# A fused attention and expert kernel: the first tile's operands shared between three engines, two stores moved, and the last and second expert slots' weights prepared elsewhere and earlier

## The chip, the core and the metric

One NeuronCore of a Trainium2 chip runs the whole program. The metric is the device time of one execution in microseconds (us). The engines are called PE (TensorE), DVE (VectorE), ACT (ScalarE), POOL (GpSimd) and SP (SyncE). SP issues most transfers; POOL issues the indirect ones.

## What is computed

The inputs are `x` (4, 512, 512), a context of the same shape, and weights. All is fp32.

```python
x = x + gamma * cross_attention(layernorm(x), ctx, ctx)      # 8 heads of 64 rows; tokens lie on the last axis
n = layernorm(x)                                             # 2048 rows of 512
shared = (silu(n @ sw_gate) * (n @ sw_up)) @ sw_down         # inner size 1408
probs  = softmax(n @ router_w.T); top 2 of 8 experts, weights normalized
routed = sum over the two experts of w * (silu(n @ w_gate[e]) * (n @ w_up[e])) @ w_down[e]   # inner size 352
out = x + routed + sigmoid(n @ shared_gate_w) * shared
```

Each fp32 operand `a` is split into `hi`, `a` rounded to the type fp32r, and `lo = a - hi`. A product is then three matmuls: hi*hi, hi*lo and lo*hi. Making a pair takes a copy and, after it, a subtraction that needs the copy.

## The kernel before

The program has three stages. The order of the instructions on each engine is written out by hand, and engines meet at semaphores only.

**Stage 1, attention (0 to about 250 us).** It goes over NT = 16 tiles of 128 rows (two heads each). `step(i)` on every engine holds work of several tiles: scores of tile i and i + 1, transposed probabilities of tile i - 1, and so on. POOL's steps begin at -1 with `queries(0)` (`xn`, the normed rows, L525), `keys_hi(0)` (`kh`, L542), `queries_hi(0)` (`qh`, L531), `queries_lo(0)` (`ql`, L536) and `keys_lo(0)` (`kl`, L546). PE's `scores(t, par, c)` (L1249) waits for `ql_done` and `kl_done`, then multiplies a chunk of 128 columns in three terms: qh with kh, qh with kl, ql with kh. Each product is two matmuls of 64 rows side by side. DVE takes the maxima (L953), ACT the exponentials (L701). At the start SP issues `x` and context tiles 0 and 1, `x` tile 2, then `small_ones` (`gamma`, the router's rows, two stores of zeros to rows past the end, and the store of `meta`, a table of 39 x 128 slots with 8 bytes each, filled with empty slots), and then `x` tile 3.

**Stage 2, the shared expert (to about 602 us).** It takes NB = 4 blocks of 512 rows; over each go SC = 11 chunks of the inner size, in `gate_up` and `down`. SP loads the weight chunks during block 0, then waits for `d_wl`, calls `load_rows(0)`, `load_block(2, 0)`, `store_out(0)` and so on. DVE makes the routing tables beside the products. POOL scatters row numbers into the table of slots. In the last block SP loads the eight experts' weights into `wex` where the shared weights are dead; the last three experts' loads go out after `store_out(3)`, at about 605 us.

**Stage 3, routed experts.** It runs over SLOTS = 39 slots of 128 rows. Slot s belongs to one expert. For a slot, POOL gathers its rows (`gather`, L647); PE transposes them (`rows3`, L1412), forms gate (bank from `wg3`) and up (from `wu3`) products (`gate_or_up`, L1471 to L1473), transposes the hidden rows (`hidden_T`, L1482) and multiplies by the down weights (`down3`, L1495 to L1497, from `wd3`: two full row chunks and a tail of 96 rows). ACT makes the hi parts (`rows_hi`, `gate_hi` L842, `up_hi`, `down_hi` L877), applies Silu (`silu3`, L868) and scales the result (`weigh`, L882). DVE makes the lo parts (`gate_lo` L1157, `up_lo` L1192, `down_lo` L1197, `hidden_T_lo` L1187) and the product of gate and up (`hidden3`, L1183). POOL splits the 96-row tail (`down_tail`, L666 and L668) and adds the result to `out` in memory (`scatter`, L658). `wg3`, `wu3` and `wd3` exist once each. So the next slot's weights are written into them as soon as the present slot's product with them has ended. PE's order in slot s: `rows3(s+2)`, gate of s+1, `hidden_T(s)`, up of s+1, `down3(s)`. `scatter(s)` first waits for the landing of `scatter(s-1)`, then for `a_y`.

Of the kernel before, what the change touches and what calls it, by code (L numbers as in the profile page):

```python
# [5 lines left out]
ALU = mybir.AluOpType  # L6
# [11 lines left out]
def xattn_moe_kernel(nc, x, ctx_in, gamma, router_w, w_gate, w_up, w_down, sw_gate, sw_up, sw_down, shared_gate_w, out):  # L18
# [54 lines left out]
    with ctx:  # L73
# [183 lines left out]
        d_r, a_r, e_r = sem("d_r"), sem("a_r"), sem("e_r")  # L257
        st_meta0, st_meta = sem("st_meta0"), sem("st_meta")
# [77 lines left out]
        def _(sp):  # L336
# [42 lines left out]
            def small_ones():  # L379
                sp.dma_start(gam[:, :], gamma.partition_broadcast(P)).then_inc(ld_small, 16)  # L380
                sp.dma_start(rg[0:E, :], router_w).then_inc(ld_small, 16)
                sp.dma_start(rg[E:NR, :], shared_gate_w.rearrange("(a h) -> a h", a=1)).then_inc(ld_small, 16)
                sp.wait_ge(g_zero, 1)
                sp.dma_start(out[T:T + P, :], zrow[:, :]).then_inc(st_pad, 16)
                sp.dma_start(xn_d[T:T + P, :], zrow[:, :]).then_inc(st_pad, 16)
                sp.wait_ge(g_const, N_CONST)
# [28 lines left out]
            load_values(1)  # L415
            load_x(2)
            small_ones()
# [21 lines left out]
            load_rows(0)  # L439
            load_block(2, 0)  # L440
# [42 lines left out]
        def _(g):  # L483
# [38 lines left out]
            def queries(t):  # L522

                g.wait_ge(g_nmr[0], t + 1)
                gp.tensor_scalar(xn[:, :], xb[t % NX][:, :], rstd[:, 0, t % 2, :], nmr[:, 0, t % 2, :], ALU.mult, ALU.add).then_inc(g_xn, 1)  # L525
# [7 lines left out]
            def queries_lo(t):  # L533

                g.wait_ge(g_qh, t + 1)
# [8 lines left out]
            def keys_lo(t):  # L544
                g.wait_ge(g_kh, t + 1)
# [43 lines left out]
            def step(i):  # L589
                if there(i + 1):  # L590
                    queries(i + 1)
                    keys_hi(i + 1)
                    queries_hi(i + 1)
# [8 lines left out]
                if there(i + 1):  # L602
# [58 lines left out]
            def down_tail(s, e):  # L661
                after(g, e_d3, s)
                if s < E:
                    g.wait_ge(ld_ex[s], 64)
                c = slice((IC - 1) * H, IC * H)
                gp.tensor_copy(wd3[0:IR, 0, c], wex[0:IR, e, 2 * W3 + (IC - 1) * H:EW]).then_inc(g_wh, 1)  # L666
                g.wait_ge(g_wh, s + 1)
                gp.tensor_tensor(wd3[0:IR, 1, c], wex[0:IR, e, 2 * W3 + (IC - 1) * H:EW], wd3[0:IR, 0, c].bitcast(F32), ALU.subtract).then_inc(g_wd, 1)  # L668
# [19 lines left out]
        def _(act):  # L688
# [42 lines left out]

            def weights_hi(c):
# [8 lines left out]
            def step(i):  # L741
                if there(i - 1):
# [131 lines left out]

            def down_hi(s, e):
# [17 lines left out]
            rows_hi(1, 1)  # L893
            silu3(0, 0)
            gate_hi(1, e1)
            up_hi(1, e1)

            def slot(s, i, j, e1, e2):
# [14 lines left out]
                if not last_slots(s, 1):  # L913
                    down_hi(s + 1, e1)
                weigh(s, 2 * i + j // 2, j)
# [4 lines left out]
        def _(dve):  # L920
# [54 lines left out]

            def weights_lo(c):
# [561 lines left out]
```

## Time and profile before

| | |
|---|---|
| median of 3 runs | 883.13 us (881.38 to 884.84) |
| the profiled execution | 884.11 us, of it 882.3 in the span from first to last instruction |
| PE / DVE / ACT / POOL busy | 851.3 / 565.9 / 502.3 / 451.4 us (96 / 64 / 57 / 51%) |
| chain that ended last | PE 94%, POOL 2%, DVE, ACT and issue 1% each |
| mean granted clock of PE | 0.990 |
| bytes moved | 81.24 MB, 92 GB/s on average |

Busy shares are of the span. The chain is followed back from the last instruction, at each step to what released it. A wait is booked to the operation that came last. PE's granted clock is given as a share of 2.4 GHz. All times in the trace count from the first instruction.

### The profile page before, as it was taken

How to read it: one execution, taken by the hardware profiler on the slowest of the kernel's cores; microseconds unless marked ns; L12 is line 12 of the kernel's file. 1: busy time of each engine (PE TensorE's matmuls, PEld its weight loads, DVE VectorE, ACT ScalarE, POOL GpSimd, SP SyncE). 2: the span in 40 equal slices, each digit the busy share in tenths (PEclk: the TensorE clock that was granted, in tenths of full speed). 3: DMA queues.
4: the chain of work that ended last, by engine and by line, in shares of the span. 5: the costliest groups of instructions: out<-in, count | busy, mean ns of one | idle time of the engine just before them, and what ended most of it. 6: DMA issues, size and time to landing. Idle time of an engine off the chain costs nothing.

```text
span 882.3 us, 13764 instructions
## 1 busy us (share of the span) xinstructions
PE 851.3 (96%) x4624; PEld 710.1 (80%) x4624; DVE 565.9 (64%) x817; ACT 502.3 (57%) x860; POOL 451.4 (51%) x434
## 2 busy tenths in 40 slices
PE   4999999999999999999999999999999999999993
PEld 3677777777788888888888888888999999999992
DVE  4899999999656414321212121117999999999991
ACT  3899999999754211211112111115888888888881
POOL 6567888876700000153330000002899999999983
PEclk9999999999999999999999999999999999999996
DMA  9214443321353212000320023547643444443442
GB/s 113 68 63 132 132 150 100 121 83 73 132 167 108 81 50 96 1 0 16 130 22 6 0 96 103 192 156 272 200 93 72 82 86 71 77 89 72 74 70 36
DMA packets 63237, 81.24 MB, mean 92 GB/s; under 512 B 15370, under 2 KB 34826, under 8 KB 63187
## 3 DMA queue, kind: packets, MB, share of 16 engines
q1 hardware_dynamic: 53426, 60.14, 22.1%
q0 software_dynamic: 9760, 20.49, 13.0%
q8 instruction: 25, 0.41, 0.2%
q14 instruction: 26, 0.20, 0.1%
HBM read 53.01 MB, written 27.60 MB: 91 GB/s over the span
## 4 chain that ended last, share of the span: by engine, by line
PE 94%; POOL 2%; DVE 1%; issue 1%; ACT 1%; DMA 0%; POOLq 0%; DVEq 0%; ACTq 0%
PE scores L1390 9%; PE scores L1388 9%; PE scores L1389 9%; PE scores L1249 7%; PE bank L1258 6%; PE bank L1402 5%; PE bank L1404 5%; PE bank L1403 5%; PE bank L1272 4%; PE bank L1496 3%; PE bank L1497 3%; PE bank L1495 3%; PE bank L1274 3%; PE scores L1471 3%; PE scores L1473 3%; PE scores L1472 3%
## 5 line engine op out<-in xcount | busy, mean ns | idle before, releaser
L1041 DVE TENSOR_TENSOR sg<-scores,sg 128x512 f32<-128x512 f32 x44 | 30.4, 692 | 200.9 <-PE scores L1390 200.8
L1388 PE MATMUL scores<-x_hl,wsp 128*128 128x512 f32 x352 | 137.2, 390 | 0.0
L1390 PE MATMUL scores<-x_hl,wsp 128*128 128x512 f32 x352 | 137.0, 389 | 0.0
L1389 PE MATMUL scores<-x_hl,wsp 128*128 128x512 f32 x352 | 136.9, 389 | 0.0
L632 POOL DMA_INDIRECT slot_rows<-msrc,posi x32 | 35.0, 1094 | 171.3 <-PE scores L1390 164.9
L647 POOL DMA_INDIRECT xg<-x_normed_rows,meta x39 | 40.3, 1034 | 160.5 <-PE scores L1412 141.9
L789 ACT ACTIVATE sg<-scores 128x512 f32<-128x512 f32 x44 | 26.3, 598 | 158.5 <-PE scores L1390 158.5
L701 ACT ACTIVATE pb<-scores,negmax 128x512 f32<-128x512 f32 x128 | 88.1, 694 | 12.8 <-DVE negmax L953 12.8
L796 ACT ACTIVATE hh<-sg 128x512 fp32r<-128x512 f32 x44 | 27.8, 631 | 114.7 <-DVE sg L1041 100.0
L963 DVE TENSOR_TENSOR ptl<-bank,pth 128x512 fp32r<-128x512 f32 x128 | 87.1, 682 | 8.4 <-ACT pth L707 8.0
L707 ACT ACTIVATE pth<-bank 128x512 fp32r<-128x512 f32 x128 | 76.7, 600 | 12.2 <-PE bank L1258 11.1
L953 DVE TENSOR_REDUCE negmax<-scores 128x2 f32<-128x1024 f32 x64 | 77.5, 1212 | 6.0 <-PE scores L1249 6.0
L668 POOL TENSOR_TENSOR wd<-wex,wd 96x512 fp32r<-96x512 f32 x39 | 79.7, 2043 | 3.3
L1258 PEld LDWEIGHTS bank<-ident,pb 128*128 128x128 f32 x512 | 61.2, 142 | 23.9 <-issue 9.8
L1258 PE MATMUL bank<-ident,pb 128*128 128x128 f32 x512 | 79.7, 280 | 0.2 <-DVE ptl L963 0.2
L1390 PEld LDWEIGHTS scores<-x_hl,wsp 128*128 128x128 f32 x352 | 66.1, 188 | 13.8
L1389 PEld LDWEIGHTS scores<-x_hl,wsp 128*128 128x128 f32 x352 | 66.1, 188 | 13.7
L1388 PEld LDWEIGHTS scores<-x_hl,wsp 128*128 128x128 f32 x352 | 66.1, 188 | 13.5
L1157 DVE TENSOR_TENSOR wg<-wex,wg 128x1408 fp32r<-128x1408 f32 x39 | 64.0, 1642 | 12.4 <-ACT wg L842 12.4
L658 POOL DMA_INDIRECT out<-y,meta x39 | 64.9, 1664 | 12.9 <-issue 5.8
L1402 PE MATMUL bank<-wsp,hh 128*128 128x512 f32 x176 | 68.8, 391 | 0.8 <-DVE tot_s L1111 0.6
L1404 PE MATMUL bank<-wsp,hl 128*128 128x512 f32 x176 | 68.5, 389 | 0.0
(177 smaller groups left out, 2231.2 us busy)
## 6 DMA issues: line engine op xcount, KB each, us to landing
wex<-in_L_ffn_w_gate SPq DMA_DIRECT2D x8, 704.0 KB, 4.5
wex<-in_L_ffn_w_up SPq DMA_DIRECT2D x8, 704.0 KB, 6.3
xb<-in_x SPq DMA_DIRECT2D x16, 256.0 KB, 2.8
cn<-in_ctx SPq DMA_DIRECT2D x16, 256.0 KB, 2.9
x_rows<-xb SPq DMA_DIRECT2D x16, 256.0 KB, 2.1
x_normed_rows<-x2n SPq DMA_DIRECT2D x16, 256.0 KB, 2.0
x_normed_transposed<-x2T SPq DMA_DIRECT2D x16, 256.0 KB, 2.0
x_hl<-x_normed_transposed SPq DMA_DIRECT2D x4, 1024.0 KB, 5.4
```

The costliest lines, as they stand in the source:

```text
L658: g.indirect_dma_start(out=out, out_offset=bass.IndirectOffsetOnAxis(ap=meta[:, s, 0:1], axis=0), in_=y3[s % 2][:, :], in_offset=None, com ...
L668: gp.tensor_tensor(wd3[0:IR, 1, c], wex[0:IR, e, 2 * W3 + (IC - 1) * H:EW], wd3[0:IR, 0, c].bitcast(F32), ALU.subtract).then_inc(g_wd, 1)
L701: sc.activation(pb[t % 2][s][:, c, :], bSS[c % 2][:, s, :], ACT.Exp, bias=negmax[:, c, s:s + 1], scale=1.0, accum_out=rsum[:, c, s:s + 1]) ...
L707: sc.activation(pth[n % 4][:, :], bT[P_BANK[n]][:, :], ACT.Copy).then_inc(a_pth, 1)
L953: ve.tensor_reduce(negmax[:, c, :], bSS[c % 2][:, :, :], AX_X, ALU.max, negate=True).then_inc(d_max, 1)
L963: ve.tensor_tensor(ptl[n % 4][:, :], bT[P_BANK[n]][:, :], pth[n % 4][:, :].bitcast(F32), ALU.subtract).then_inc(d_ptl, 1)
L1258: ins = te.transpose(bT[P_BANK[n]][:, q * P:(q + 1) * P], pb[par][s][:, q, c * P:(c + 1) * P], ident[:, :])
L1388: te.matmul(bk[:, :], hi, xhi, start=(h == 0), stop=False)
L1389: te.matmul(bk[:, :], hi, xlo, start=False, stop=False)
L1390: ins = te.matmul(bk[:, :], lo, xhi, start=False, stop=(h == HC - 1))
L1402: te.matmul(bY[tt][:, :], th, hi, start=(c == 0), stop=False)
L1404: ins = te.matmul(bY[tt][:, :], tl, hi, start=False, stop=(c == SC - 1))
```

## The change

There are four parts.

1. The first tile's operands no longer come from POOL alone. DVE makes `kh` and `kl` (`first_keys`) ahead of the second tile's norm, and `ql` (`first_queries_lo`) behind it; ACT makes `qh` (`first_queries_hi`); POOL keeps `xn`. PE's first chunk waits for `a_q0` and `kl_done`, and for `ql_done` only ahead of the third term. POOL's second `xn` waits for the first `ql`.
2. `small_ones` keeps the three small loads and goes ahead of `x` tile 2. The two stores of zeros (`pads`) move to SP's step 2, the empty table (`empty_slots`) to behind `load_rows(0)`.
3. In the last slot (38) the down weights go into `wg3` and their tail into `wu3`, which no later product uses. They wait for the last gate and up product instead of the last use of `wd3`. PE transposes the last hidden rows ahead of the last column group of slot 37's `down3`. ACT's `weigh` of slot 37 comes behind its copy of the last hidden rows.
4. ACT's and DVE's splitting of the second slot's gate weights comes ahead of the first slot's Silu and gate-up product.

```diff
+                if i == 2:
+                    pads()
...
             load_values(1)
+            small_ones()
             load_x(2)
-            small_ones()
...
             load_rows(0)
+            empty_slots()
             load_block(2, 0)
...
             def down_tail(s, e):
-                after(g, e_d3, s)
+                if s < SLOTS - 1:
+                    after(g, e_d3, s)
...
+                w, c = wd3, slice((IC - 1) * H, IC * H)
+                if s == SLOTS - 1:
+                    g.wait_ge(e_u3, SLOTS)
+                    w, c = wu3, slice(0, H)
...
+            def first_queries_hi():
+                act.wait_ge(g_xn, 1)
+                sc.activation(qh[0][:, :], xn[:, :], ACT.Copy).then_inc(a_q0, 1)
...
+            def last_down_hi(e):
+                act.wait_ge(e_g3, SLOTS)
+                sc.activation(wg3[:, 0, 0:2 * H], wex[:, e, 2 * W3:2 * W3 + 2 * H], ACT.Copy).then_inc(a_wd, 1)
...
             rows_hi(1, 1)
+            gate_hi(1, e1)
             silu3(0, 0)
-            gate_hi(1, e1)
...
+            def first_keys():
+                dve.wait_ge(ld_cn[0], 16)
+                ve.tensor_copy(kh[0][:, :], cn[0][:, :]).then_inc(d_k0, 1)
+                dve.wait_ge(d_k0, 1)
+                ve.tensor_tensor(kl[0][:, :], cn[0][:, :], kh[0][:, :].bitcast(F32), ALU.subtract).then_inc(kl_done, 1)
+            def first_queries_lo():
+                dve.wait_ge(a_q0, 1)
+                ve.tensor_tensor(ql[0][:, :], xn[:, :], qh[0][:, :].bitcast(F32), ALU.subtract).then_inc(ql_done, 1)
...
             def step(i):
+                if i == -1:
+                    first_keys()
                 if there(i + 2):
                     first_norm(i + 2)
+                if i == -1:
+                    first_queries_lo()
...
+            def last_down_lo(e):
+                dve.wait_ge(a_wd, SLOTS)
+                ve.tensor_tensor(wg3[:, 1, 0:2 * H], wex[:, e, 2 * W3:2 * W3 + 2 * H],
+                                 wg3[:, 0, 0:2 * H].bitcast(F32), ALU.subtract).then_inc(d_wd, 1)
...
             rows_lo(1, 1)
+            gate_lo(1, e1)
             hidden3(0, 0)
-            gate_lo(1, e1)
...
                 if c == 0:
-                    pe.wait_ge(ql_done, t + 1)
+                    if isinstance(t, int) and t == 0:
+                        pe.wait_ge(a_q0, 1)
+                    else:
+                        pe.wait_ge(ql_done, t + 1)
                     pe.wait_ge(kl_done, t + 1)
...
+                    if isinstance(t, int) and t == 0 and c == 0 and n == 2:
+                        pe.wait_ge(ql_done, 1)
...
                     if c == IC - 1:
                         pe.wait_ge(g_wd, s + 1)
-                    hi, lo = (wd3[0:n, a, c * H:(c + 1) * H] for a in range(2))
+                        w, at = tail
+                        if isinstance(s, int) and s == SLOTS - 2:
+                            hidden_T(s + 1, j + 1)
+                    hi, lo = (w[0:n, a, at:at + H] for a in range(2))
```

## Rows read from the trace of the kernel before

**Rows 1.** The page's chain that ended last, share of the span by engine.

```profile
PE 94%; POOL 2%; DVE 1%; issue 1%; ACT 1%; DMA 0%; POOLq 0%; DVEq 0%; ACTq 0%
```

**Rows 2.** PE's waits: who for whom, us in total, times, longest.

```profile
PE bank L1495 <- DVE hT L1187: 3.5, 1, 3.5
PE bank L1471 <- DVE wg L1157: 1.7, 1, 1.7
```

**Rows 3.** Timeline of the start: start us, us, engine, line [idle before, releaser].

```profile
5.38 0.26 POOL L519 TENSOR_SCALAR nmr<-aggr,rstd 128x1 f32<-128x1 f32 x1
5.75 0.77 POOL L525 TENSOR_SCALAR xn<-xb,rstd,nmr 128x512 f32<-128x512 f32 x1
...
7.02 0.69 DVE L926 BATCH_NORM_STATS2 stats<-xb 128x6 f32<-128x512 f32 x1 [2.48 <-DMA xb<-in_x]
...
8.94 1.26 POOL L546 TENSOR_TENSOR kl<-cn,kh 128x512 fp32r<-128x512 f32 x1
...
10.35 0.80 PE L1249 MATMUL scores<-kh,qh 64*128 64x512 f32 x2 [10.35 <-POOL kl L546]
```

**Rows 4.** Timeline at 239 us: POOL's small operation beside a DVE subtraction.

```profile
238.65 2.08 DVE L978 TENSOR_TENSOR wsp<-stg,wsp 128x1536 fp32r<-128x1536 f32 x1 [1.06 <-ACT wsp L734]
...
239.09 1.77 POOL L519 TENSOR_SCALAR nmr<-aggr,rstd 128x1 f32<-128x1 f32 x1
```

**Rows 5.** Timeline of SP's queue, and POOL's cast of the third context tile.

```profile
5.70 8.92 SPq L340 DMA_DIRECT2D xb<-in_x  x1
...
24.13 0.61 POOL L542 CAST kh<-cn 128x512 fp32r<-128x512 f32 x1
...
304.68 1.77 SPq L428 DMA_DIRECT2D xr<-x_rows  x4
325.31 0.37 SPq L376 DMA_DIRECT2D x_hl<-x_normed_transposed  x1
```

**Rows 6.** DMA issues: the third context tile, issued at 14.88; last figure: landing.

```profile
cn<-in_ctx SPq DMA_DIRECT2D x1, 256.0 KB, 7.9
```

**Rows 7.** Timeline of ACT and DVE between the first and second slot.

```profile
604.15 0.47 ACT L868 ACTIVATE h<-scores 128x352 f32<-128x352 f32 x1 [0.81 <-PE scores L1473]
604.51 1.37 ACT L842 ACTIVATE wg<-wex 128x1408 fp32r x1
...
605.24 0.65 DVE L1177 TENSOR_TENSOR xT<-scores,xT 128x512 fp32r<-128x512 f32 x1
...
606.57 1.61 DVE L1157 TENSOR_TENSOR wg<-wex,wg 128x1408 fp32r<-128x1408 f32 x1
```

**Rows 8.** PE by windows (busy, PEclk, DMA share, GB/s), and PE's timeline at 342 us.

```profile
609.00:613.00 4.00, 4.00 (x18) 0.57 1.07 399
...
342.58 0.50 PE L1402 MATMUL bank<-wsp,hh 128*128 128x512 f32 x1 [0.58 <-DVE tot_s L1111]
```

**Rows 9.** Timeline of POOL's first two scatters.

```profile
620.75 1.63 POOL L658 DMA_INDIRECT out<-y,meta  x1 [0.15 <-issue]
...
629.51 1.61 POOL L658 DMA_INDIRECT out<-y,meta  x1 [1.99 <-DMA out<-y,meta]
```

**Rows 10.** Timeline of the end: the last slots' weights and scatters.

```profile
862.13 1.57 POOL L658 DMA_INDIRECT out<-y,meta  x1 [0.16 <-issue]
...
864.01 1.06 ACT L877 ACTIVATE wd<-wex 128x1024 fp32r x1 [3.58 <-PE bank L1497]
...
865.21 1.97 DVE L1197 TENSOR_TENSOR wd<-wex,wd 128x1024 fp32r<-128x1024 f32 x1 [2.78 <-ACT wd L877]
...
867.00 1.63 POOL L658 DMA_INDIRECT out<-y,meta  x1 [0.90 <-DMA out<-y,meta]
...
872.80 1.55 POOL L658 DMA_INDIRECT out<-y,meta  x1 [4.17 <-ACT y L882]
```

**Rows 11.** Source view of the scatter line, last five: time from start to landing.

```profile
DMA to landing us min/median/max: 4.4/4.8/5.0
```

**Rows 12.** The chain in order of time: six score products of one chunk.

```profile
19.37 1.65 PE scores L1249 x6
```

More of the change, by code:

```diff
@@ L257, in xattn_moe_kernel @@
         d_r, a_r, e_r = sem("d_r"), sem("a_r"), sem("e_r")
+        d_k0, a_q0 = sem("d_k0"), sem("a_q0")
         st_meta0, st_meta = sem("st_meta0"), sem("st_meta")
@@ L524, in queries @@
                 g.wait_ge(g_nmr[0], t + 1)
+                after(g, ql_done, 1 if t == 1 else 0)
                 gp.tensor_scalar(xn[:, :], xb[t % NX][:, :], rstd[:, 0, t % 2, :], nmr[:, 0, t % 2, :], ALU.mult, ALU.add).then_inc(g_xn, 1)
@@ L544, in keys_lo @@
             def keys_lo(t):
-                g.wait_ge(g_kh, t + 1)
+                g.wait_ge(g_kh, t)
+                after(g, kl_done, 1 if t == 1 else 0)
                 gp.tensor_tensor(kl[t % 2][:, :], cn[t % 2][:, :], kh[t % 2][:, :].bitcast(F32), ALU.subtract).then_inc(kl_done, 1)
@@ L591, in step @@
                     queries(i + 1)
+                if there(i + 1) and i + 1 > 0:
                     keys_hi(i + 1)
@@ L601, in step @@
                         first_weights(1, n)
-                if there(i + 1):
+                if there(i + 1) and i + 1 > 0:
                     queries_lo(i + 1)
@@ L912, in slot @@
                         act.wait_ge(st_out[tt], 16 * NB)
-                if not last_slots(s, 1):
+                if not last_slots(s, 2):
                     down_hi(s + 1, e1)
-                weigh(s, 2 * i + j // 2, j)
+                elif not last_slots(s, 1):
+                    last_down_hi(e1)
+                if isinstance(s, int) and s == SLOTS - 1:
+                    weigh(s - 1, 2 * i + (j - 1) // 2, j - 1)
+                if not (isinstance(s, int) and s == SLOTS - 2):
+                    weigh(s, 2 * i + j // 2, j)
             over_slots(act, slot, reads_experts=True)
@@ L1221, in slot @@
                     up_lo(s + 2, e2)
-                if not last_slots(s, 1):
+                if not last_slots(s, 2):
                     down_lo(s + 1, e1)
+                elif not last_slots(s, 1):
+                    last_down_lo(e1)
             over_slots(dve, slot, reads_experts=True)
@@ L1485, in down3 @@
             def down3(s, j):
+                w, tail = wd3, (wd3, (IC - 1) * H)
+                if isinstance(s, int) and s == SLOTS - 1:
+                    w, tail = wg3, (wu3, 0)
                 pe.wait_ge(d_ht, s + 1)
@@ L1508, in slot @@
                     gate_or_up(s + 1, j + 1, 0)
-                hidden_T(s, j)
+                if not (isinstance(s, int) and s == SLOTS - 1):
+                    hidden_T(s, j)
                 if not last_slots(s, 1):
```

12 lines of the change are left out of this document (8 added, 4 removed).

## The prediction

> **What bounds the kernel now.** I read the chain of work that ended last first: 94% of it is TensorE (PE) [rows 1]. So only moments at which PE waits are worth money, and the list of PE's waits names them: apart from the very start only two last over 1 us, 3.5 us before the last `down3` and 1.7 us before the second slot's gate product [rows 2]. The third, and longest, is the start: the first `scores` product begins at 10.35 us, released by POOL's `kl` [rows 3]. The change works at these three places. At each I ask what is late next, because a wait that goes may only uncover another.
>
> **First tile shared out.** Before, POOL makes all four operands in a row: `xn` 5.75 to 6.52, then two casts, then `ql` and `kl`, until 10.20 [rows 3]. After, POOL makes only `xn`; ACT casts `qh`; DVE makes `kh` and `kl` while POOL still works on the norm, and later `ql`. PE starts on `a_q0` and `kl_done`. `xn` ends at 6.52; ACT's copy of 512 elements is taken at 0.65 us, half of 1.06 us for 1024 plus overhead [rows 10], with 0.1 us ahead of it; and PE follows its releaser by 0.15 us (10.20 to 10.35). That gives 7.4, so 2.95 us at best. DVE is idle for the 2.48 us before 7.02, so from 4.54; `kh` can begin there, and even with both passes at 0.7 us `kl` is there at 6.0. `ql` stands behind the second tile's `bn_stats`, which ends at 7.71 [rows 3], so it is there at about 8.4. The six products of a chunk take 1.65 us [rows 12], so the pair that needs `ql` is due 1.1 us after the first, at 8.5. No wait.
>
> What speaks against it: DVE now works on two SBUF operands while POOL does `rstd`, `nmr` and `xn`. Later in the trace POOL's `nmr` needed 1.77 us, against 0.26 here [rows 3], begun inside a DVE subtraction of 2.08 us and ended with it [rows 4]. The price here is bounded by nothing and by the whole of DVE's two short passes that POOL can meet, 0.7 us; I take 0.35, since `rstd` and `nmr` leave holes between them. The start gives 2.25 to 2.95, I take 2.6.
>
> The Trainium skill (SBUF — State Buffer, section "SBUF: two separate sides") says that DVE and POOL lock a shared port pair for a whole instruction, and that an fp32 copy from SBUF to SBUF on DVE, and one with two SBUF inputs, take it. The trace agrees, by the pair of operations at 239 us; by that rule alone both passes of `first_keys` would hold POOL, and the start would give the lower end, 2.25 us.
>
> From the first product to the second tile every step hangs on the one before (PE, DVE maximum, ACT exponential), so it all moves with it, and from there PE is nearly full. POOL's second-tile operands move by only about 1.2 us, but they are ready long before their use. ACT's first work is now a copy; should this add a table load, it falls into the idle time ahead of the first exponential and costs nothing.
>
> **Stores moved.** The two zero stores and the empty table leave the first 6 us. The table is many small packets: SP's issue behind it was held for 8.92 us [rows 5], and the third context tile needed 7.9 us to land, until 22.8 [rows 6]. POOL's cast of it began at 24.13 [rows 5], 1.3 us later. So the stores cost nothing before, but with the start 2.6 us earlier that cast would be due at 21.5 and would wait 1.3 us. Moving them keeps the gain whole. At their new places: the pads go in step 2, two SP issues of 0.4 us; the table goes behind `load_rows(0)`, and SP issues nothing from 306.5 until the next activation block at 325.31 [rows 5], 18.8 us, twice the 8.92 that the queue was held. Behind it stand `load_block(2, 0)` and `store_out(0)`, both waiting on PE anyway; POOL's wait on `st_meta0` comes later. Zero, with this hole as cover; were it gone, 9 us of SP.
>
> **Second slot's gate weights ahead of Silu.** Before: ACT does Silu 604.15 to 604.62, then the gate copy to 605.88; DVE does `xT` to 605.89, `hidden3` to 606.66, the gate's low part 606.57 to 608.18; PE restarts at 608.33 [rows 2, 7]. After: the copy ends at 605.52, DVE starts the low part at about 605.82, and PE at 607.58: 0.75 us. `hidden3` now ends at 607.95 and `up_lo` at 609.5; PE wants the first after the gate product and the second at 609.8, so nothing new is late. Silu first ends at 606.0, before ACT's `wu` copy is released.
>
> The clock adds to it. After the 1.7 us of idle PE's granted clock falls: over 609 to 613 it averages 0.57, so 4 x 0.43 = 1.7 us are lost there [rows 8]. Does it fall after 0.9 us of idle? The longest idle time that I found at the fast level without a fall is 0.58 us [rows 8]; 0.9 is nearer to that than to 1.7. I take it that the clock stays, with a counted loss of 1.6 (the last piece falls beside the up product's wait). That makes 2.35 us.
>
> How much reaches the end? The loads of the last three experts fill the DMA engines just then and do not move. POOL's first `scatter` (620.75) landed only just before 629.51, 8.8 us on, and POOL sat 1.99 us for it before the next [rows 9]; the gathers that feed PE stand behind it in POOL's order. If that landing keeps its absolute place, nothing of 2.35 survives; if it moves with its issue, all does. No row settles it; 8.5 us or so against the 4.4 to 5.0 of the quiet tail [rows 11] looks like sharing from the issue on, less like waiting for a fixed end, so I take three quarters: 1.8, bounds 0 and 2.35.
>
> **Last slot's down weights in dead buffers.** Before, ACT's `wd` copy (864.01, 1.06 us) waits for `down3(37)`, DVE's low part runs 865.21 to 867.18, `hT` follows, and PE starts after 3.5 us of idle time, near 867.7 [rows 2, 10]. After, `wg3` is free once the last gate product has ended, and ACT, idle for 3.58 us before 864.01, copies from 860.4; DVE, idle for 2.78 us before 865.21, subtracts from 862.4 to 864.4 at the latest; `hidden_T(38)` already sits inside `down3(37)`. `hT` is ready at about 864.9 and PE starts at 865.0, 2.7 us sooner. POOL's tail into `wu3` follows `scatter(36)` (to 863.7) and takes 2.2 us as now: 865.9, in time for the third column.
>
> But the end isn't PE. `scatter(s)` waits for the landing of `scatter(s-1)`. `scatter(36)` starts at 862.13, and `scatter(37)` at 867.00, held by that landing, not by its data [rows 10]. Nothing ahead of `scatter(36)` changes, so 867.00 stays. Landing takes 4.4 to 5.0 us [rows 11], plus 0.27 to notice: `scatter(38)` can start at 871.7 to 872.3, against 872.80 now. 0.5 to 1.1 us; I take 0.6, as the same scatter took 5.0 before. What follows it (9.5 us to the end) is unchanged. So some 2 of PE's 2.7 us are lost.
>
> **The sum.** 2.6 + 1.8 + 0.6 = 5.0 us off the profiled run's 884.11 (span 882.3 and 1.8 around it): 879.1. That run is 1.0 above the median of 883.13, so against the median 878.1.
>
> **Rivals.**
> - *The clock falls all the same.* Then the middle gives 0.75, about 0.6 of it to the end: total 3.8, 879.3 against the median. For it: 0.9 us lies beyond any gap known to be harmless. Chance 0.25.
> - *The landing keeps its place.* The expert loads end where they did, and POOL's second scatter with them starts where it did; the middle gives 0: total 3.2, 879.9. For it: the loads are what stretches the landing from under 5 to over 8 us. Against it: twice the quiet time is also what sharing alone would give. Chance 0.17.
> - *The end follows PE.* The last scatter lies 5.1 us behind PE's start. Held by nothing else, it would come 2.7 us sooner, and by an estimate 4 if the clock also stays up through the shorter idle time: 3.4 more than forecast, 874.7. The wait rows speak against it [rows 10]. Chance 0.04.
> - *Slower: the clock rises later.* At 19.37 us six score products still take 1.65 us [rows 12], 0.43 us for 512 columns where two run side by side, which is the 1.2 GHz level. A start that leaves more gaps could put the rise off. Each us at half the clock costs 0.5, so from 10 us of delay the gain of 5 is eaten; 14 us, about one tile of attention, give 885.1, slower than before by 2. The order of PE's work speaks against it, as it is the same. Chance 0.03.
> - *The start isn't freed.* If the second tile's rows land 1 us later than 7.02, `ql` is late on DVE and PE stops at the third term; with the full port loss the start gives 1.5, total 3.9: 879.2. Less traffic now stands in the queue, which speaks against it. Chance 0.06.
>
> **How the numbers follow.** My forecast has 0.45: 878.1, its own range 876.7 to 879.2. Taking in the bounds (2.25 to 2.95, 0 to 2.35, 0.5 to 1.1) the total is 2.8 to 6.4; 0.8 us at either side for the measurement gives 875.9 to 881.2. Half a per cent, 4.4 us, about what a measurement can tell from no change, lies inside: over it are most of the forecast and the end that follows PE; below it the clock, the landing and the start. Faster 0.50, same 0.46, slower 0.04.
>
> **What would show it.** First `scores` at 7.5 to 8.1, released by ACT's `qh`; POOL's `rstd` or `nmr` longer than 0.6 and 0.3 beside DVE. PE's idle time ahead of the second gate product about 0.9, granted clock 1.00 behind it. `scatter(37)` about 4.9 us behind `scatter(36)`, and the last one released by a landing, no longer by ACT's `y`. Wrong would be a first product after 8.5, a clock below 1.00 in the middle, or a last scatter that follows `y`.

## The result, and the profile after

The changed kernel takes 878.37 us (median, 875.78 to 878.98) where the kernel before takes 883.67 us (881.38 to 885.06). The ratio is 0.9951, 95% interval 0.9936 to 0.9966: about half a per cent faster. The profiled execution took 878.98 us with a span of 877.2 us, against 884.11 and 882.3 us, so the two traces differ by 5.1 us. The sum of the prediction was 5.0.

The page's chain that ended last, by engine, after the change; it answers to [rows 1]. The DMA share has risen from 0% to 2%: the end now hangs on landings.

```profile
PE 91%; POOL 2%; DMA 2%; issue 2%; DVE 1%; ACT 1%; POOLq 0%; DVEq 0%; ACTq 0%
```

PE's waits (who for whom, total us, times, longest), answering to [rows 2]:

```profile
PE scores L1308 <- ACT qh L751: 7.4, 1, 7.4
...
PE scores L1471 <- DMA xg<-x_normed_rows,meta: 1.2, 1, 1.2
PE bank L1530 <- DVE wg L1204: 1.1, 1, 1.1
...
PE bank L1561 <- DVE hT L1234: 0.5, 1, 0.5
```

The wait before the last `down3` went from 3.5 to 0.5 us and the one before the second slot's gate product from 1.7 to 1.1. A new one of 1.2 us has come in, for a gather.

The start, from the timeline after (start us, us, engine, line, idle before and releaser), answering to [rows 3]:

```profile
4.46 0.42 DVE L1011 CAST kh<-cn 128x512 fp32r<-128x512 f32 x1
4.70 0.62 POOL L524 TENSOR_TENSOR rstd<-vare,mhalf 128x1 f32<-128x1 f32 x1 [1.45 <-DVE vare L976]
4.91 0.69 DVE L1013 TENSOR_TENSOR kl<-cn,kh 128x512 fp32r<-128x512 f32 x1
5.42 0.32 POOL L528 TENSOR_SCALAR nmr<-aggr,rstd 128x1 f32<-128x1 f32 x1
...
5.84 0.77 POOL L535 TENSOR_SCALAR xn<-xb,rstd,nmr 128x512 f32<-128x512 f32 x1
6.64 0.63 ACT L751 ACTIVATE qh<-xn 128x512 fp32r<-128x512 f32 x1 [4.57 <-POOL xn L535]
7.30 0.69 DVE L1017 TENSOR_TENSOR ql<-xn,qh 128x512 fp32r<-128x512 f32 x1 [1.00 <-ACT qh L751]
7.37 0.80 PE L1308 MATMUL scores<-kh,qh 64*128 64x512 f32 x2 [7.37 <-ACT qh L751]
```

Four operands on three engines, and PE starts 2.98 us earlier (7.37 against 10.35). `xn` begins 0.09 us later than before, which is all that POOL lost beside DVE.

The middle, ACT and DVE between the first and the second slot, answering to [rows 7], and PE's restart:

```profile
601.40 1.38 ACT L865 ACTIVATE wg<-wex 128x1408 fp32r x1 [1.02 <-PE scores L1532]
...
602.69 0.44 ACT L891 ACTIVATE h<-scores 128x352 f32<-128x352 f32 x1
603.01 1.62 DVE L1204 TENSOR_TENSOR wg<-wex,wg 128x1408 fp32r<-128x1408 f32 x1
...
604.78 0.40 PE L1530 MATMUL bank<-wg,xT 128*128 128x352 f32 x1 [1.08 <-DVE wg L1204]
```

PE by windows there (us, busy, PEclk, DMA share, GB/s), answering to [rows 8], where the granted clock was 0.57:

```profile
609.00:613.00 4.00, 4.00 (x25) 1.00 1.06 364
```

Behind it, POOL's first scatters and the gather between them, answering to [rows 9], and the products that wait for that gather (slot 5's row transposes):

```profile
615.84 1.64 POOL L670 DMA_INDIRECT out<-y,meta  x1 [0.16 <-issue]
617.78 0.99 POOL L659 DMA_INDIRECT xg<-x_normed_rows,meta  x1 [0.31 <-issue]
...
625.00 2.79 POOL L670 DMA_INDIRECT out<-y,meta  x1 [2.61 <-DMA out<-y,meta]
```

```profile
625.85 0.66 PE L1471 MATMUL scores<-ident,xg 128*128 128x128 f32 x4 [1.23 <-DMA xg<-x_normed_rows,meta]
```

And the end, answering to [rows 10]: the three last scatters and the last weighing of `y`.

```profile
857.80 1.57 POOL L670 DMA_INDIRECT out<-y,meta  x1
...
862.75 0.69 ACT L910 ACTIVATE y<-bank,meta 128x512 f32<-128x512 f32 x1 [2.15 <-PE bank L1563]
862.78 1.57 POOL L670 DMA_INDIRECT out<-y,meta  x1 [1.42 <-DMA out<-y,meta]
867.66 1.55 POOL L670 DMA_INDIRECT out<-y,meta  x1 [3.31 <-DMA out<-y,meta]
```

The last `y` is there 4 us before the last scatter can use it: that scatter waits for its predecessor's landing, no longer for ACT's `y`.

**A ruler for all runs.** Each slot's rows are transposed on PE ahead of its products, and the starts of these transposes serve as marks. Four distances cut each execution into pieces: the first product to slot 0's transposes; slot 2's to slot 3's; slot 2's to slot 8's (with slot 5's between); and the last slot's transposes to the last scatter. All are differences of start times in the timeline of each run's trace, in us.

```
execution                 first   to slot 0   2 to 3   2 to 5   2 to 8   last rows    span
                          product                                        to scatter
before                    10.35     588.04    10.21    23.78    44.28     22.07      882.3
the change                 7.37     588.05     8.02    22.77    42.91     21.27      877.2
e12 the change again       7.52     588.06     8.02    22.85    43.02     21.71      878.2
e1  both stores early      7.45     591.67     8.04    22.71    43.06     21.28      881.1
e8  zero rows early        7.31     586.99     8.06    22.68    42.78     21.30      876.1
e9  table early            7.59     590.83     8.05    22.89    42.99     21.41      880.4
e2  gate first only       10.48     588.10     8.04    22.73    43.07     22.67      882.0
e3  filled gap            10.54     586.88     8.61    23.38    43.48     22.29      880.8
e10 tail only             10.38     585.11     8.61    23.53    43.68     21.11      878.0
e4  more last products     7.43     586.89     8.02    22.70    42.85     21.61      876.5
e6  scatter between        7.43     586.99     8.03    22.69    42.94     21.06      876.0
e5  expert 7 late          7.55     585.06     8.02    21.38    41.42     21.21      878.7
e11 expert 7 one earlier   7.58     586.97     8.05    21.98    42.09     21.47      876.0
e7  both                   7.60     586.90     8.03    21.57    41.67     20.82      874.7
```

By these pieces the change gained 2.98 (start) + 1.37 (44.28 - 42.91) + 0.80 (22.07 - 21.27) = 5.15 us; the pieces in between differ by 0.01.

Two of these pieces vary between executions of the same code, so a difference of two single executions holds that variation too. The old tail took 22.07, 22.67 and 22.29 us (before, e2, e3), the changed one 21.11 to 21.71 in eight executions: on average 1.0 us less. From slot 2 to slot 8 the kernel before has 44.28, but its code took 43.48 and 43.68 in e3 and e10, where the clock did not fall.

### The profile page after: what moved, and what is told of

The parts are those of the page before. It is cut to its first block, busy times and chain, and to the rows that moved or that the text cites. A ratio compares the mean times of both kernels' runs of the same rounds, so it can differ in the third digit from the quotient of the medians.

```text
span 877.2 us, 13766 instructions
## 1 busy us (share of the span) xinstructions
PE 848.1 (97%) x4624; PEld 707.6 (81%) x4624; DVE 566.7 (65%) x820; ACT 503.3 (57%) x861; POOL 448.7 (51%) x430
## 4 chain that ended last, share of the span: by engine, by line
PE 91%; POOL 2%; DMA 2%; issue 2%; DVE 1%; ACT 1%; POOLq 0%; DVEq 0%; ACTq 0%
PE scores L1449 9%; PE scores L1447 9%; PE scores L1448 9%; PE scores L1308 7%; PE bank L1317 6%; PE bank L1461 5%; PE bank L1463 5%; PE bank L1462 5%; PE bank L1331 4%; PE bank L1333 3%; PE bank L1562 3%; PE bank L1563 3%; PE bank L1561 3%; PE bank L1530 3%; PE bank L1531 3%; PE bank L1532 3%
```

## The experiments

**The stores (e1, e8, e9).** The prediction priced them at 1.3 us if they stayed; by the time of this first run I thought even less. e1 is the changed kernel with both stores back:

```diff
-            small_ones()
             load_x(2)
+            small_ones()
+            pads()
+            empty_slots()
             load_x(3)
```

with the calls at the later places taken out.

> The changed kernel with the two zero stores and the empty table back in their old places at the start. The prediction said that this costs 1.3 us with the early start: POOL's cast of the third context tile, due at 21.1, would wait for a landing at about 22.8. Theory now: the cast waits, but PE does not use that tile before about 33.6 us, some 9 us after POOL would be done with it, so the end moves by 0 to 0.1 us (the second tile's rows land near 7.0 again, so the first low query part is ready at about 8.45 where PE wants it at 8.36). Look at: first product 7.4, start of the cast, and PE's lead over the kernel before at a late point of stage 1 (3.0 by the theory, 1.7 by the prediction).

Measured: 882.85 us beside 882.9 us for the kernel before; span 881.1. SP's queue and DVE, timeline of e1:

```profile
5.19 0.49 SPq L393 DMA_DIRECT2D slot_rows<-meta  x1
5.72 12.12 SPq L342 DMA_DIRECT2D xb<-in_x  x1
17.96 0.36 SPq L347 DMA_DIRECT2D cn<-in_ctx  x1
```

```profile
20.23 0.69 DVE L995 TENSOR_TENSOR ptl<-bank,pth 128x512 fp32r<-128x512 f32 x1 [0.16 <-ACT pth L723]
24.95 0.69 DVE L958 BATCH_NORM_STATS2 stats<-xb 128x6 f32<-128x512 f32 x1 [4.02 <-DMA xb<-in_x]
```

The load of x's fourth tile, which stands right behind the table, took 12.12 us to issue. DVE reached its statistics at 20.9 (in the changed kernel they run at 21.20 without a wait) and sat 4.02 us, and everything behind them in its order, `ptl` for PE above all, sat too. PE then waited 2.96 us, and slot 0 began at 599.12, 0.73 us later than before. The whole gain of the start was gone. So the move of the stores was not a precaution: without it the first part is worth nothing.

PE's wait is not the whole price. Behind it the products of 512 columns take 0.6 to 0.8 us until about 30.5, the 1.2 GHz level, where they took 0.4 to 0.5 ahead of it:

```profile
28.18 0.78 PE L1330 MATMUL bank<-pth,vs 128*128 128x512 f32 x1
```

Against e4, in which the clock of the first 25 us rises and falls at the same products, e1 reaches slot 0 after 591.67 instead of 586.89 us from its first product: 4.8 us, of which 3.15 had gone by the products at 27.42 and 1.65 go in the four microseconds behind them. The 3.6 us against the change (588.05) are less, as the change's clock rose later.

Which of the two stores is it? e8 puts only `pads()` back, e9 only `empty_slots()`; like e1, both have `small_ones` behind `load_x(2)` again.

> The changed kernel with only the two stores of zero rows (256 KB each) back among the first loads, ahead of the load of x's fourth tile; the table of empty slots stays late. Theory (it is the table's small packets that hold the queue): the issue of the load of x's fourth tile takes under 3 us (12.12 with both stores early), VectorE's statistics of that tile don't wait, first matmul at 7.4, span 877.2 give or take 1 (the clock's rise in the first 25 us differs by 1 us between executions). Rival (the bytes of the zero rows hold it): that issue takes over 6 us, VectorE waits 2 to 4 us there, span 880 to 881.

> The changed kernel with only the table of empty slots stored early, ahead of the load of x's fourth tile; the zero rows stay late. Theory (the table's small packets): the issue of x's fourth tile is held 9 to 12 us, VectorE's statistics of that tile wait 2.5 to 4 us, TensorE waits some 3 us near 27, span 880 to 881.2. Rival (the zero rows): held under 3 us, no wait, 877.2 give or take 1.

Measured: e8 877.83 us, e9 882.19 us, beside 884.25 for the kernel before. With the zero rows early the same load is issued in 0.44 us. With the table early, e9's SP queue, DVE and PE:

```profile
4.29 0.41 SPq L393 DMA_DIRECT2D slot_rows<-meta  x1
4.74 8.16 SPq L342 DMA_DIRECT2D xb<-in_x  x1
13.02 0.36 SPq L347 DMA_DIRECT2D cn<-in_ctx  x1
13.42 2.38 SPq L342 DMA_DIRECT2D xb<-in_x  x1
```

```profile
24.24 0.69 DVE L959 BATCH_NORM_STATS2 stats<-xb 128x6 f32<-128x512 f32 x1 [2.74 <-DMA xb<-in_x]
```

```profile
26.71 0.98 PE L1317 MATMUL bank<-ident,pb 128*128 128x128 f32 x4 [2.03 <-DVE ptl L996]
```

It is the table: 39 KB, in e9's list of DMA issues 19.7 us from issue to landing, while 512 KB of zero rows only brought the second x tile to DVE 0.9 us later (6.50 against 5.61), which nothing waited for. The first 20 us of the kernel before hold 5288 packets under 512 bytes, of 6355. The Trainium skill (DMA: Bandwidth & Descriptors, section "Why small descriptors are slow (HBM only)") puts the slowness of small descriptors down to a fixed cost of every packet and descriptor; the late landing of the 39 KB agrees in direction, and its size is what the runs give. That the number of packets is what holds the queue is an inference: no run stored the table in larger ones.

How long the table holds the queue is not fixed either. With the old start (before, e2, e3, e10) the issue behind it took 8.92 to 10.28 us and that x tile landed at 21.45 to 22.78, in no case later than DVE's use (24.19 in the kernel before, 22.40 in e10). In e1 and e9 it landed at 24.92 and 24.22, where DVE wanted it at 20.9 and 21.5. So only part of the price comes from asking 3 us earlier: with the old landings DVE, due at 21.2 in the change, would have waited 0.25 to 1.6 us. The rest is that the tile landed later, and why it did no run shows.

**The middle (e2, e3).** e2 is the kernel before with only the fourth part, the gate weights ahead of Silu on ACT and DVE:

```diff
-            silu3(0, 0)
             gate_hi(1, e1)
+            silu3(0, 0)
```

and in the same way `gate_lo` ahead of `hidden3`.

> The kernel before with part 4 alone: the second slot's gate weights ahead of Silu on ACT and DVE. Theory: PE's idle time ahead of the second gate product falls from 1.66 to 1.08 us, the granted clock stays 1.00 over 609 to 613, PE leads the kernel before by 2.2 us at the rows of slot 3, loses 0.8 us of it to the gather behind the first scatter, and keeps 1.3 to 1.4 to the end: span about 881.0. Rival, the clock depends on something else: it falls again, lead 0.6 at the end, 881.7. Rival, the landing takes nothing: lead 2.2 to the end, 880.1.

Measured: 883.72 us, span 882.0, beside 882.9. PE idles 1.09 us instead of 1.66, the clock stays at 1.00, and slot 3's transposes come 2.17 us earlier after slot 2's than before (8.04 against 10.21). At slot 5 PE waits 1.16 us for the gather, and at slot 8 1.21 us of the lead are left (43.07 against 44.28). Of these the last scatter keeps 0.61, since the tail took 0.60 longer (22.67 against 22.07), for a reason told with e10.

e3 is the kernel before with five products more, whose results nobody reads, put into PE's idle time ahead of that gate product:

```diff
+FILL = 5
...
+                if isinstance(s, int) and s == 0:
+                    pe.wait_ge(a_wd, 1)
+                    for _ in range(FILL):
+                        te.matmul(bY3[1][:, :], wd3[:, 0, 0:P], wd3[:, 0, 0:H], start=True, stop=True)
                 if not last_slots(s, 1):
                     gate_or_up(s + 1, j + 1, 0)
```

> The kernel before, with five extra 512-column products on PE in its idle time ahead of the second gate product (their result is overwritten and not used). Nothing else moves earlier. Theory, idle time is what lets the clock fall: the granted clock stays 1.00 over 609 to 613, and PE leads the kernel before by 1.6 us at the rows of slot 3 though its gate product still starts at 608.3; of that some 0.8 to 1.4 us is left at the end, by the gather. Rival, the fall comes from another thing in that place, such as the traffic of the expert loads or a fixed time: the clock falls all the same and PE leads by 0.

Measured: 882.54 us, span 880.8. Granted clock 1.00, slot 2 to 3 in 8.61 us, 1.60 less than before, from the clock alone. That looked like proof that the idle time brings the clock down, until e10.

**The tail alone (e10).** The kernel before with only the third part: `last_down_hi`, `last_down_lo`, the last `down_tail` in `wu3`, and `hidden_T(38)` inside `down3(37)`.

```diff
-                if not last_slots(s, 1):
+                if not last_slots(s, 2):
                     down_hi(s + 1, e1)
+                elif not last_slots(s, 1):
+                    last_down_hi(e1)
```

> The kernel before with only the last slot's down weights in the gate's and up's buffers. Theory (the end follows the chain of scatters): TensorE's wait of 3.5 us ahead of the last down products shrinks to 0.5 and its clock stays full, so the last y is there at 867.1 instead of 871.35; the last scatter is then released by the scatter before it and starts at 872.0 instead of 872.80; span 881.5, that is 0.8 less than before. Rival (the end follows TensorE): the last scatter starts within 1 us of the last y, at 868.5, span 878.

Measured: 879.78 us, span 878.0, 3.5 us less than expected. None of the surplus is in the tail: by the ruler the tail gave 0.96 (22.07 against 21.11), near the 0.8 expected, and the last scatter waits for a landing. The rest is 2.93 us between the first product and slot 0, in code that is the kernel before's, and 0.60 between slots 2 and 8. Of the 2.93 us 2.90 are there at the `scores` products that begin at 26.80 in the kernel before and at 23.93 in e10, and they come from products at the two levels of the clock (last section). In the middle of e10, first PE's restart and then PE by windows:

```profile
605.43 0.40 PE L1493 MATMUL bank<-wg,xT 128*128 128x352 f32 x1 [1.66 <-DVE wg L1172]
```

```profile
605.00:609.00 4.00, 3.57 (x23) 1.00 1.04 354
609.00:613.00 4.00, 4.00 (x25) 1.00 1.07 360
```

The same idle time, 1.66 us, and this time the clock didn't fall. So at this place it may fall or not after 1.66 us; after 1.08 us it fell here in none of the eleven executions that have this gap (the change and e2, and all made from the change). Slot 2 to 3 took 8.61 us in e3 and in e10, so e3's filled gap did no more than an execution without a fall gives anyway.

The tail of e2, which keeps the old one, shows the second thing that e10 removes. PE's timeline, the last slot's nine down products, first and last:

```profile
866.68 0.80 PE L1495 MATMUL bank<-wd,hT 128*128 128x512 f32 x1 [3.49 <-DVE hT L1187]
867.28 0.63 PE L1496 MATMUL bank<-wd,hT 128*128 128x512 f32 x1
...
870.26 0.63 PE L1497 MATMUL bank<-wd,hT 96*128 96x512 f32 x1
```

They stand 0.43 us apart (867.28 to 867.70), the 1.2 GHz level, and take 4.2 us to `y` at 870.93. After the 0.47 us of idle time in the changed kernel the same nine take 2.4 us (860.35 to `y` at 862.75), at 2.4 GHz. In the kernel before the clock came down within the products that follow the 3.5 us of idle time (0.47 to 0.63 us each from 868.29 on). In e2 it was down from the first of them, so the last scatter, which follows `y` in the old tail, kept 0.6 of the 1.2 us.

**Does the end follow PE? (e4)** The changed kernel, with the first six of the last slot's nine down products done twice (the first time into a bank that is then begun anew).

```diff
+                if isinstance(s, int) and s == SLOTS - 1:
+                    for c in range(IC - 1):
+                        for a in range(3):
+                            te.matmul(bY3[j % 2][:, :], hT3[j % 2][:, a // 2, c, :], w[:, a % 2, c * H:(c + 1) * H],
+                                      start=(c == 0 and a == 0), stop=(c == IC - 2 and a == 2))
```

> The changed kernel with the first six products of the last slot's down product done twice (the first pass is overwritten), 1.4 us more on PE at the very end. Theory, the chain of scatters sets the end: last y 1.4 us later, last scatter still about 4.9 us behind the one before it and still released by its landing, span unchanged at 877.2 within 0.3 at equal starts. Rival, the end follows PE: 1.4 us longer.

Measured: 878.25 us, span 876.5. The last `y` came 17.76 us after the last row transposes (863.06 less 845.30) instead of 16.36, 1.40 later. The last scatter came after 21.61 us, inside what the changed tail shows without this edit (21.11 to 21.71). The end follows the chain of scatters.

**The gather behind the experts' loads (e5, e11).** The middle's lead of 2.19 us at slot 3 shrinks by 1.2 at slot 5. Theory: the loads of experts 5 to 7 fill the DMA engines and stretch scatter 0's landing (8.9 us; the median is 4.9) and slot 5's gather (8.0). e5 holds the last expert's pieces (gate, up, down) until the down products of the 3rd, 4th and 5th slot are done:

```diff
+HOLD = 3
...
+                after(sp, e_d3, HOLD if e == E - 1 else 0)
...
+                after(sp, e_d3, HOLD + 1 if e == E - 1 else 0)
...
+                after(sp, e_d3, HOLD + 2 if e == E - 1 else 0)
```

> The changed kernel, the last expert's three loads held until the down products of the 3rd, 4th and 5th slot are done. Theory (the load of the experts' weights stretches the first scatter's landing, 8.9 us, and the gather of slot 5, 8.0 us, where quiet ones take 4.6): scatter 0 lands in 5 to 7 us, TensorE's wait of 1.23 us at slot 5's rows falls to under 0.5, its lead of 5.15 us at slot 3 is kept to 4.7 or more at slot 8, span 876.4 give or take the clock's 1 us at the start. Rival (the landing is the scatter's own, or the late loads only move the collision): the wait stays over 0.8 or one as long appears at slots 6 to 9; span 877.2 give or take 1.

Measured: 880.48 us, span 878.7. Half of the theory holds: scatter 0 landed in 5.8 us and slot 5's gather in 5.2, slot 5's transposes began without a wait at 21.38 us (22.77 in the change), slot 8's at 41.42. But the last piece came too late. ACT's timeline:

```profile
642.82 1.38 ACT L869 ACTIVATE wg<-wex 128x1408 fp32r x1 [4.40 <-DMA wex<-in_L_ffn_w_down]
```

Every use of an expert waits for all of its four transfers. The last one was issued at 635.61, and ACT wanted the gate weights at 638.4. PE lost 4.0 us there, plus a fallen clock (0.66 over 645 to 650): from slot 8 to the last slot 206.26 us went by instead of 200.40, which the span shows only in part, as e5 has one of the two shortest starts (585.06). e11 asks for each piece one slot earlier (`HOLD = 2`).

> As the kernel with the last expert paced, each piece one slot earlier: the gate weights wait for the down products of the 2nd slot, the up weights for the 3rd, the down weights for the 4th. Theory: slot 5's row transposes start 21.4 us after slot 2's as there (22.8 in the changed kernel), and now nothing waits later, since the expert is there by some 18 us ahead of the last piece's landing in that kernel's terms, that is about 6 us before it is wanted: slot 8 at 41.4 us after slot 2 (42.9), span 1.5 less than the changed kernel's in the same mode of the clock at the start. Rival (the gate weights, issued right behind the gather of slot 5, stretch it again): slot 5 at 22.3 to 22.8, span within 0.5 of the changed kernel's.

Measured: 877.77 us, span 876.0. No late wait; 0.42 us of wait stayed at slot 5 (21.98), and slot 8 came at 42.09: 0.7 to 1.0 us less than in the executions with the change's loads (42.78 to 43.06), half of what was expected. The gate piece is issued at 617.17, beside slot 5's gather, which landed in 7.2 us (5.2 in e5); that this piece costs the other half, as the rival had it, is argued and not shown, since in e7, with the same loads, the gather landed in 6.8 us and PE did not wait for it. At the end little of it is seen, since its first product and its tail were 0.2 us late each.

**The chain of scatters (e6).** The change, with scatter 36 between the cast and the subtraction of slot 37's down tail on POOL.

```diff
                 gp.tensor_copy(w[0:IR, 0, c], ...).then_inc(g_wh, 1)
+                if between is not None:
+                    scatter(between)
                 g.wait_ge(g_wh, s + 1)
                 gp.tensor_tensor(w[0:IR, 1, c], ...)
```

> The changed kernel with the scatter of slot 36 issued on GpSimd between the cast and the subtraction of slot 37's down tail instead of behind both. Theory (the end is the chain of three scatters, each waiting for the one before it to land): that scatter is issued some 2.2 us earlier, the next 1.4 us earlier, the last one 19.9 us after the last slot's row transposes instead of 21.3; TensorE waits up to 0.4 us for the late subtraction, which the chain hides. Span 1.4 less than the changed kernel's in the same mode of the clock's rise (875.8 by the profiled one's 877.2). Rival (the end follows TensorE and the last y): the last scatter keeps its place or comes 0.3 later, 21.3 to 21.6 us after the row transposes.

Measured: 877.77 us, span 876.0. POOL's timeline:

```profile
855.32 1.63 POOL L670 DMA_INDIRECT out<-y,meta  x1 [0.89 <-DMA out<-y,meta]
856.41 1.86 POOL L687 TENSOR_TENSOR wd<-wex,wd 96x512 fp32r<-96x512 f32 x1
857.64 2.17 POOL L683 CAST wu<-wex 96x512 fp32r x1
859.89 1.28 POOL L687 TENSOR_TENSOR wu<-wex,wu 96x512 fp32r<-96x512 f32 x1
861.33 1.57 POOL L670 DMA_INDIRECT out<-y,meta  x1 [0.16 <-issue]
866.47 1.55 POOL L670 DMA_INDIRECT out<-y,meta  x1 [3.56 <-DMA out<-y,meta]
```

Scatter 36 came 1.5 us earlier (9.91 us after the last row transposes, 11.41 in the change), but scatter 37 only 0.5: it was held by POOL's own tail of the last slot, whose cast took 2.17 us beside a DVE subtraction (L1246) that itself took 2.33; in the change the two took 1.19 and 1.22. The end got 0.2 us (21.06 against 21.27), no more than executions of the unchanged tail differ by (21.11 to 21.71). My 1.4 had counted the landing and not POOL's queue: a new wait took the old one's place.

**Both edits (e7), beside the change again (e12).** The paced pieces of e11 and the early scatter of e6.

> Both: the paced loads of the last expert (2nd, 3rd, 4th slot) and the scatter of slot 36 between the cast and the subtraction. If both theories hold, 1.5 + 1.4 = 2.9 us less than the changed kernel: median 875.5 where that has 878.4, some 0.991 of the kernel before. If only one holds, 877. If neither, 878.4.

> The changed kernel once more, beside the one with both edits on the same chip: 878.4 (877 to 879.2), single executions apart by up to 3 us as the clock rises early or late in the first 25 us.

Measured: e7 875.92 us (875.39 to 878.18), ratio to before 0.9919 (0.9898 to 0.9941); e12 878.40 us (877.72 to 879.95), 0.9945 (0.9924 to 0.9965). e7 is the fastest kernel of the study, and five of its six executions lie below e12's lowest, though the two intervals overlap. By the ruler its edits give 1.1 to 1.4 us between slots 2 and 8 (41.67 against 42.78 to 43.06; no wait at slot 5 this time) and 0.3 to 0.9 in the tail (20.82 against 21.11 to 21.71), and 1.4 to 1.8 in the span against e8 and e4, whose start took as long. The remainder of the 2.5 us between the medians is within what the start's clock does from one execution to the next.

## Why the prediction was right, and where not

The total was close, 5.0 us against 5.15 by the pieces; the median came out at 878.37 for 878.1. The terms were less good than their sum: the start was 0.4 under, the middle 0.4 over and the tail 0.2 under. That these cancelled is luck, and so is that both profiled executions had the same stretch from the first product to slot 0 (588.04 and 588.05), which varies by 3.0 us. What releases PE at the start, the idle times that shrink and the chain of scatters were forecast rightly; the price of the stores and the share that passes in the middle were not.

- **The start.** Mechanism right, and its size just over the upper bound of 2.95: 2.98 for a forecast of 2.6. The step that was mis-sized is "The price here is bounded by nothing and by the whole of DVE's two short passes that POOL can meet, 0.7 us; I take 0.35". POOL's `rstd`, `nmr` and `xn` slipped by 0.09 in all. `rstd` took 0.62 (0.58 before) and `nmr` 0.32 us (0.26 before), so nothing like a full DVE pass was waited for. The Trainium skill (SBUF — State Buffer, section "SBUF: two separate sides") has the lock held for a whole instruction; in this place the trace shows far less. In e6 a cast on POOL and a subtraction on DVE beside it both took nearly twice their time, so the price is real elsewhere; what decides, no run here tells. `ql` wasn't waited for, as forecast, and was there at 7.99 instead of 8.4: the second tile's statistics ahead of it began at 5.61, not 7.02. With the zero rows early they began at 6.50 (e8) and 7.00 (e1). So the rival in which the start isn't freed is out.
- **The stores.** At their new places they cost nothing, as forecast: the pads are issued at 51.52 and 51.99, the table at 303.54, and SP's next issue is at 322.36. The step that failed is "with the start 2.6 us earlier that cast would be due at 21.5 and would wait 1.3 us": leaving them costs 3.6 us (e1 against the change, to slot 0) or 4.8 (against e4, with the same clock at the start), and the one that waits first is DVE, for the x tile right behind the table, not POOL for the context tile. I followed the transfer that the profile of before shows as late and did not ask who uses the one whose issue was held for 8.92 us [rows 5]. The kernel before would still have given only 0.25 us for it (landing at 21.45, DVE at 21.2); that the table holds longer with the early start stood in no row. As the change moves the stores, this stood in no term.
- **The middle, idle time.** Forecast 0.75, measured 0.58 (1.66 less 1.08). The copy on ACT begins 0.22 us later than Silu did (601.40 plus the 2.97 us that slot 0 came earlier is 604.37, against 604.15). Both are released by the same product, the last of slot 0's gate; Silu followed its end by 0.04 us, the copy follows it by 0.25. The step that put the copy at Silu's start had this 0.2 us at nothing; what it goes into, no run shows. The product, in the kernel before and after the change:

```profile
603.79 0.32 PE L1473 MATMUL scores<-wg,xT 128*128 128x352 f32 x1
```

```profile
600.83 0.32 PE L1532 MATMUL scores<-wg,xT 128*128 128x352 f32 x1
```

- **The middle, clock.** "I take it that the clock stays" held in every execution with this gap, and the rival of the falling clock is out. But the 1.6 us that it was to give back are a loss of one execution of two: e10 has the same 1.66 us of idle time and no loss. What it is worth at the end is small either way: at slot 8 before stands 0.60 behind e10, since e10 waits 1.40 us for slot 5's gather and before 0.04. Where the clock did not fall, the fourth part is worth 0.4 to 0.9 us at slot 8 (43.48 and 43.68 against 42.78 to 43.07), so 0.6 to 0.8 of the 1.37 hang on the fall in this execution of before.
- **How much passes.** Three quarters of 2.35 were forecast, 1.37 of 2.19 came, or 63%. "The landing keeps its place" is refuted: scatter 0 was issued 4.91 us earlier and scatter 1, which waits for its landing, started 4.51 earlier. The step that fell short named the scatter as what binds. It is slot 5's gather behind it, whose landing went from 7.1 to 8.0 us when it moved deeper under the loads. e5 shows that the loads stretch it: with the last expert's away the gather lands in 5.2 us and that wait is gone.
- **The tail.** PE's last products started 3.0 us sooner than the lead explains (2.7 forecast), and the end took 0.80 of it (0.6 forecast, bounds 0.5 to 1.1); e10 alone gives 0.96, and the average over all executions is 1.0. The mis-sized term is the landing of `scatter(37)`, taken near the upper end of 4.4 to 5.0 us; it was 4.6. e4 shows the reason given, the chain of scatters, to be the right one, so the rival in which the end follows PE is out.
- **The slower rival**, a later rise of the clock, did not happen: the change took 588.05 us from its first product to slot 0, before 588.04. But it named a real size. That stretch has three lengths, below.

## What to carry to other kernels

When a stage is to start earlier, list what is queued behind each held DMA issue and who uses it, and do not trust the old landing times: here a table of 39 KB in small packets, harmless before, would have eaten all 3 us of the gain, through an engine that nobody had on the list and a load that landed up to 3.5 us later than before. Ahead of comparing two single executions, cut both at fixed points of the program: 3 us of difference in stage 1 were the clock, and only the pieces behind it told what an edit did. And when a wait for a landing goes, look at the issuing engine's own queue next: it took 0.9 of the 1.4 us that e6 was to give at scatter 37.

## What the runs showed of the hardware that was not expected

- **The clock's rise at the start comes at one of several moments.** PE's `scores` products take 0.80 and 0.66 us for a pair of 512 columns at 1.2 GHz, 0.50 and 0.40 at 2.4 GHz. In e10 the level changed by 14.8 us, in e5 by 12.0, in e3 between 20.5 and 22.9, in the kernel before between 23.9 and 26.8; in e1, e4 and e7 it rose by 12, fell again by 14.5 and rose once more by 23. From the first product to slot 0 this gives 588.04 to 588.10 us in four executions, 586.88 to 586.99 in six and 585.06 and 585.11 in two, with the old start and with the new one. That is up to 3.0 us, as much as the start's gain, and a good part of the 4 us between single executions of one kernel. (e1 and e9 are left out, for their waits.) The Trainium skill (TensorE: Matmul & The Clock Gate, section "Part 1: The HAM clock gate (the "warmup" mystery)") says that the number of slow products at the start varies between runs of one kernel; the traces here agree. PEclk in the windows reads 1.00 in most of these stretches all the same, so there the duration of a product is the better witness.

PE by windows over 16 to 20 us, first the kernel before, then e7; in both the `scores` products of these microseconds take 0.8 and 0.66 us:

```profile
16.00:20.00 4.00, 2.73 (x14) 1.00 0.91 83
```

```profile
16.00:20.00 4.00, 4.00 (x16) 0.50 0.00 0
```

The first case, e10 at 14.82, and the same products in the kernel before, from PE's timelines:

```profile
14.82 0.50 PE L1271 MATMUL scores<-kh,qh 64*128 64x512 f32 x2 [0.38 <-ACT pb L706]
```

```profile
14.80 0.80 PE L1249 MATMUL scores<-kh,qh 64*128 64x512 f32 x2
```

- **The idle time alone does not say whether the clock falls.** After 1.66 us it fell in one execution of two. It did not fall after 1.08 us at the same place in eleven, nor after waits of 1.09 to 1.40 us at slot 5 in ten. But at the start it fell behind a wait of only 0.86 us, at about 13.8 in e1, e4 and e7; in e5 and e10 it stayed up at the same product behind 0.86 and 0.85 us, and behind 1.13 us at a later one. After longer waits it fell every time: 2.03 us (e9), 2.96 (e1), 3.49 ahead of the old tail's last products (before, e2, e3; in the kernel before only at the third product) and 3.98 (e5).
- **A small store can hold the queue where a large one doesn't.** 39 KB in small packets held the next issues for 8.2 + 2.4 us (e9) to 12.1 us (e1) and landed after 14.7 to 19.7 us; 512 KB of zero rows alone held nothing (e8).
- **An accumulating scatter landed in 4.4 to 5.1 us in the quiet tail and in 8.5 to 9.1 beside the experts' loads**; with the last expert held back it was 5.0 to 5.8 at the same place (e5, e7, e11).
